# Rows of later expert tiles found while experts run, expert weights in 36 pieces, transposes one tile earlier, loops written out

## The diff under test

Routing finds the rows of the first 12 tiles only (4 lots of 3). The other 60 tiles are found in the expert stage: while tile k runs, TensorE takes two fp16 matmuls for tile k + 12, ScalarE one sign count, VectorE one or two comparisons or the writing of the slots; the expert weights' product of tile k + 1 also waits for the row found for tile k - 1. All expert weights are fetched in 36 pieces between the loads of mixing, and the constant tables behind them, still in mixing. In mixing the transposes of tile l + 1 stand ahead of the gate of tile l. The weights of tokens are computed ahead of the ranks, the experts of tiles behind the comparisons. The loops over groups of tiles on all engines are written out, so that addresses are constants. The buffer of gathered rows takes the place of the mixing stage's inputs.

```diff
+PIECES = (C + len(HC) + 2) * (E // 2)
...
                 for l in range(RX):
                     sp.dma_start(xt[:, l, :], x[l * P:(l + 1) * P, :]).then_inc(x_in[l], 16)
-                fetch(sp, 0)
-                for l in range(BODY):
-                    load(1, l)
-                fetch(sp, 1)
-                for k in range(2):
-                    sp.wait_ge(o_out[k], PAIRS // 2 * 32)
-                with sp.Fori(2, NT // BODY) as n:
+                for n in range(1, NT // BODY):
+                    if n == NT // BODY // B:
+                        for k in range(2):
+                            sp.wait_ge(o_out[k], PAIRS // 2 * 32)
                     for l in range(BODY):
                         load(n, l)
-                    fetch(sp, n)
+                        k = (n - 1) * BODY + l
+                        for piece in range(k * PIECES // (NT - BODY), (k + 1) * PIECES // (NT - BODY)):
+                            fetch(sp, piece)
+                constants(sp)
 
             @block.gpsimd
...
                 def body(n, more):
                     for l in range(BODY):
-                        transposes(n, l)
+                        if l + 1 < BODY:
+                            transposes(n, l + 1)
+                        elif more:
+                            transposes(n + 1, 0)
                         if l + LEAD < BODY:
                             project(n, l + LEAD)
                         elif more:
@@ -960,7 +964,8 @@
 
                 for l in range(LEAD):
                     project(0, l)
-                with pe.Fori(0, NT // BODY - 1) as n:
+                transposes(0, 0)
+                for n in range(NT // BODY - 1):
                     body(n, True)
                 body(NT // BODY - 1, False)
 
...
+class Picks:
...
+    TILES, LOTS0 = 3, 4
+    LOTS, RUNS, RL = ST // TILES, NT * E // P, 4
...
+    def buffers(self, m):
+        self.between = m.sb("r_between", [P, ST])
+        self.runs = m.sb("r_runs", [P, self.RUNS, P + 1], F16)
+        self.run_start = m.sb("r_run_start", [P, self.RUNS, self.LOTS])
+        self.begun = m.sb("r_begun", [P, self.RL, self.RUNS, self.TILES * P], F16)
+        self.signs = m.sb("r_signs", [P, 2, P])
+        self.balance = m.sb("r_balance", [P, self.RL, self.TILES])
...
-                sp.dma_start(tri[:], before).then_inc(const_in, 16)
-                sp.dma_start(iota[:], experts).then_inc(const_in, 16)
-                sp.dma_start(starts[:], tile_start).then_inc(const_in, 16)
-                sp.dma_start(number[:], slot_number).then_inc(const_in, 16)
-                sp.dma_start(pos[:], positions).then_inc(const_in, 16)
-                sp.dma_start(idn[:], ident).then_inc(const_in, 16)
-                sp.dma_start(first_step[:], row_step).then_inc(const_in, 16)
-                fetch(sp)
                 sp.wait_ge(weights_done, B)
...
-                def pick(n, l):
-                    k = n * RL + l
-                    pe.wait_ge(begun_done, (k + 1) * RUNS)
-                    pe.wait_ge(token_done, k + 1)
+                def pick(l):
+                    pe.wait_ge(begun_done, (l + 1) * RUNS)
                     for t in range(TILES):
                         for c in range(RUNS):
                             last = nc.tensor.matmul(picked[l][:, t * (P + 1):(t + 1) * (P + 1)],
@@ -1190,28 +1187,26 @@
                                                     start=(c == 0), stop=(c == RUNS - 1))
                     last.then_inc(pick_done, 1)
-                with pe.Fori(0, LOTS // RL) as n:
-                    for l in range(RL):
-                        pick(n, l)
+                for l in range(picks.LOTS0):
+                    pick(l)
...
+                dve.wait_ge(ratio_done, 1)
+                then(nc.vector.tensor_scalar(one_more[:], ratio[:], 1.0, None, ALU.add))
+                then(nc.vector.reciprocal(gates[:, 0, :], one_more[:]))
+                then(nc.vector.tensor_tensor(gates[:, 1, :], ratio[:], gates[:, 0, :], ALU.mult))
+                then(nc.vector.tensor_tensor(weighted[:], mask[0][:], gates[:, 0, :].unsqueeze(2).broadcast_to([P, NT, E]),
+                                             ALU.mult))
+                dve.wait_ge(both_done, 1)
+                then(nc.vector.tensor_tensor(mask[1][:], mask[1][:], gates[:, 1, :].unsqueeze(2).broadcast_to([P, NT, E]),
+                                             ALU.mult))
+                for b in range(B):
+                    t = slice(b * NB, (b + 1) * NB)
+                    nc.vector.tensor_tensor(weights[:, t, b, :], weighted[:, t, :], mask[1][:, t, :],
+                                            ALU.add).then_inc(weights_done, 1)
+
                 dve.wait_ge(ones_set, 1)
...
+                def experts_of_tiles():
+                    then(nc.vector.tensor_scalar(expert_f[:], starts[:], ends[:, 0:1], None, ALU.is_ge))
+                    for e in range(1, E - 1):
+                        then(nc.vector.scalar_tensor_tensor(out=expert_f[:], in0=starts[:], scalar=ends[:, e:e + 1],
+                                                            in1=expert_f[:], op0=ALU.is_ge, op1=ALU.add))
+                    then(nc.vector.tensor_copy(tile_expert[:], expert_f[:]))
...
-                for l in range(LEAD):
-                    begin(0, l)
-                with dve.Fori(0, LOTS // RL - 1) as n:
-                    body(n, True)
-                body(LOTS // RL - 1, False)
-                dve.wait_ge(kept, LOTS)
-                dve.wait_ge(row_kept, LOTS)
-
-
-def run_experts(nc, ident, w1, w2, b1, b2, weights_in, tile_expert, slot_token, slot_row, rows_bc, h2_dram,
+                for l in range(picks.LOTS0):
+                    begin(l)
+                experts_of_tiles()
+                for l in range(picks.LOTS0):
+                    find(l)
+                dve.wait_ge(kept, picks.LOTS0)
+                dve.wait_ge(row_kept, picks.LOTS0)
...
+        xt = mixer.ot[:].rearrange("p o g t -> p (o g t)")[:, 0:RX * ROW].rearrange("p (r n) -> p r n", n=ROW)
+        LOT, LOTS0, RUNS, PICK = picks.TILES, picks.LOTS0, picks.RUNS, HF
...
+                def pick(n, l):
+                    p = n * BODY + l
+                    lot, t = l // LOT, l % LOT
+                    pe.wait_ge(begun_done, (n * LOTS0 + lot + 1) * RUNS)
+                    for c in range(RUNS):
+                        last = nc.tensor.matmul(pz[l % 2][:, PICK:PICK + P + 1],
+                                                picks.begun[:, lot, c, t * P:(t + 1) * P], picks.runs[:, c, :],
+                                                start=(c == 0), stop=(c == RUNS - 1))
+                    last.then_inc(pick_done, 1)
...
                         turn(n, l)
+                        if more:
+                            pick(n, l)
                         if l < count - 2 or more:
                             transposes(*ahead(n, l, 2))
+                        if more:
+                            pe.wait_ge(token_done, 2 + n * BODY + l)
+                        elif l == 0:
+                            pe.wait_ge(token_done, 2 + LAST * BODY)
                         if l < count - 1 or more:
...
+                def count_rows(n, l):
+                    p = n * BODY + l
+                    act.wait_ge(pick_done, BODY + p + 1)
+                    act.wait_ge(token_done, p + 1)
+                    nc.scalar.activation(picks.signs[:, l % 2, :], pz[l % 2][:, PICK:PICK + P], ACT.Sign, scale=-1.0,
+                                         bias=picks.between[:, bass.ds(p + BODY, 1)],
...
+                        if more:
+                            count_rows(n, l)
...
+                def begin(n, lot, c):
+                    m = n * LOTS0 + lot
+                    if m + LOTS0 < picks.LOTS:
+                        dve.wait_ge(pick_done, (m + 1) * LOT)
+                        nc.vector.tensor_scalar(picks.begun[:, lot % LOTS0, c, :], picks.pos[:],
+                                                picks.run_start[:, c, m + LOTS0:m + LOTS0 + 1], None,
+                                                ALU.is_ge).then_inc(begun_done, 1)
+                def find(n, l):
+                    p = n * BODY + l
+                    lot, t = l // LOT, l % LOT
+                    dve.wait_ge(count_done, p + 1)
+                    nc.vector.scalar_tensor_tensor(out=picks.token[:, lot, t:t + 1], in0=picks.balance[:, lot, t:t + 1],
+                                                   scalar=0.5, in1=pz[l % 2][:, PICK + P:PICK + P + 1],
+                                                   op0=ALU.mult, op1=ALU.add).then_inc(token_done, 1)
+                def keep(n, lot):
+                    m = n * LOTS0 + lot
+                    at = bass.ds((m + LOTS0) * LOT, LOT)
+                    dve.wait_ge(token_done, 2 + (m + 1) * LOT)
+                    nc.vector.tensor_scalar(slot_token[:, at], picks.token[:, lot, :],
```

(164 more changed lines are left out.)

## The program it belongs to

```
h = layernorm(x) * (1 + ca) + sa
x = x + ga * attention(h)                  # 2 x 2048 tokens, width 512, 16 heads, 4 groups, causal, ALiBi
h = layernorm(x) * (1 + cb) + sb
scores = h @ gate_w.T + gate_b + bias      # 8 experts
top_scores, top_idx = top_k(scores, 2); gates = softmax(top_scores)
comb = sum(one_hot(top_idx) * gates)
h1 = silu(einsum('td,ehd->teh', h, w1) + b1)          # hidden width 352
y  = einsum('teh,edh->ted', h1, w2) + b2
return x + gb * einsum('ted,te->td', y, comb)
```

## Baseline

| what | value |
|---|---|
| time, median of 3 runs | 2017.24 us (2015.94 to 2017.76) |
| profiled execution, time and span | 2011.23 us, 2009.5 us |
| busy over the span | TensorE 94%, VectorE 74%, ScalarE 62%, GpSimd 16% |
| first residual of mixing to the last choice | 1340.6 to 1513.9 us |
| routing, first VectorE operation to the last slot row | 1515.3 to 1576.9 us |
| first gather of expert rows | 1578.8 us |
| TensorE's granted clock, 1380 to 1480 us (mixing) | 1.00 |
| the same, 1500 to 1580 us (end of mixing, routing) | 0.50 |
| the same, 1700 to 1900 us (experts) | 1.00 |
| TensorE busy, 1700 to 1900 us | 200.00 us of 200 |
| time of the 16 DMA engines in use, 1380 to 1420 us / 1520 to 1540 us | 0.72 / 1.01 |

### Its profile

How to read it: one execution, slowest core, us unless ns; L and a number is a source line. 1 busy time by engine, 2 the same in 40 slices (tenths; PEclk the granted TensorE clock), 3 DMA queues, 4 the chain that set the end, 5 groups by cost and what they waited for, 6 DMA issues and landing times. The chain is left out here.

```text
span 2009.5 us, 48582 instructions
## 1 busy us (share of the span) xinstructions
PE 1882.4 (94%) x17507; PEld 1364.0 (68%) x17508; DVE 1477.5 (74%) x3315; ACT 1245.9 (62%) x2388; POOL 315.6 (16%) x360
## 2 busy tenths in 40 slices
PE   6899899999999999999999999989983699999996
PEld 3455588888888888888888888855552455555553
DVE  3433388888888888888888888847886466666665
ACT  3334499999999999999999999931113322222221
POOL 0100000200000000000000000010000245544553
PEclk9899899999999999999999999999985799999998
DMA  8464313121122131312221312127757155545543
GB/s 284 155 195 144 94 43 101 41 63 36 46 52 52 31 72 31 73 31 52 52 52 31 73 29 64 40 89 235 231 177 223 45 93 93 94 93 96 92 90 63
DMA packets 118602, 183.10 MB, mean 91 GB/s; under 512 B 19544, under 2 KB 70744, under 8 KB 115616
## 3 DMA queue, kind: packets, MB, share of 16 engines
q1 hardware_dynamic: 76896, 94.31, 17.7%
q0 software_dynamic: 20768, 48.33, 11.9%
q10 hardware_dynamic: 20736, 37.76, 5.1%
HBM read 115.31 MB, written 65.03 MB: 90 GB/s over the span
## 5 line engine op out<-in xcount | busy, mean ns | idle before, releaser
L807 PE MATMUL a_t<-a_idn,a_xs 128*128 128x128 f32 x4352 | 630.7, 277 | 3.9 <-ACT a_pt L746 2.0
L730 ACT ACTIVATE a_xs<-a_xs,a_mn 128x1664 f32<-128x1664 f32 (+15 forms) x512 | 613.5, 1200 | 9.2 <-DVE a_mn L681 5.8
L681 DVE CUSTOM_DVE_ANT_0 a_xs<-a_s,a_dist 128x1024 f32<-128x1024 f32 (+7 forms) x512 | 497.9, 983 | 101.6 <-PE a_s L782 99.1
L807 PEld LDWEIGHTS a_t<-a_idn,a_xs 128*128 128x128 f32 x4352 | 495.0, 141 | 108.8 <-issue 49.0
L746 ACT ACTIVATE a_pt<-a_t 128x512 f32<-128x512 f32 x704 | 409.0, 595 | 83.8 <-PE a_t L807 78.6
L782 PE MATMUL a_s<-a_kp,a_qp 128*128 128x512 f32 (+3 forms) x1280 | 447.3, 415 | 8.1 <-DVE a_mn L681 3.5
L691 DVE COPY a_pt<-a_t 128x512 f32<-128x512 f32 x384 | 264.3, 688 | 58.0 <-PE a_t L807 55.9
L819 PE MATMUL a_o<-a_pt,v_all 128*32 128x128 f32 x8704 | 290.9, 275 | 0.0
L819 PEld LDWEIGHTS a_o<-a_pt,v_all 128*32 128x32 f32 x8704 | 221.9, 109 | 61.6 <-issue 47.0
L782 PEld LDWEIGHTS a_s<-a_kp,a_qp 128*128 128x128 f32 x1280 | 205.1, 192 | 26.6 <-DVE a_mn L681 21.3
L681 DVE CUSTOM_DVE_ANT_0 a_xs<-a_s,a_dist,a_mn 128x1024 f32<-128x1024 f32 (+7 forms) x256 | 207.1, 809 | 1.1 <-PE a_s L782 1.0
(11 more groups left out here) (149 smaller groups left out, 1571.2 us busy)
## 6 DMA issues: line engine op xcount, KB each, us to landing
a_qp<-q_dram SPq DMA_DIRECT2D x256, 128.0 KB, 3.3
g_wo<-x SPq DMA_DIRECT2D x32, 256.0 KB, 4.7
q_dram<-p_hi ACTq DMA_DIRECT2D x32, 256.0 KB, 2.6
q_dram<-p_lo ACTq DMA_DIRECT2D x32, 256.0 KB, 3.8
a_kp<-k_dram SPq DMA_DIRECT2D x32, 256.0 KB, 6.3
o_dram<-a_os POOLq DMA_DIRECT2D x128, 64.0 KB, 1.8
g_ot<-o_dram SPq DMA_DIRECT2D x32, 256.0 KB, 3.7
g_xt<-x SPq DMA_DIRECT2D x32, 256.0 KB, 2.7
```

The costliest lines, as they stand in the source:

```text
L681: nc.vector.tensor_tensor_reduce(out=xs[:, n % XR, r, row:row + b - a], in0=sp_ps[hs % 2][:, 0:b - a], in1=dst[:, off + a:off + b], scale= ...
L730: nc.scalar.activation(xs[:, n % XR, r, a:b], xs[:, n % XR, r, a:b], ACT.Exp, scale=-1.0, bias=mn[:, n % XR, r, 1 + small:2 + small], accu ...
L807: last = nc.tensor.transpose(bank(n, b)[:, r * P:(r + 1) * P], xs[:, n % XR, r, b * P:(b + 1) * P], idn[:])
```

## On the chip

New time over old: 1.0034, so close to no change.

The changed kernel takes 2024.01 us (median of 6 runs, 2020.34 to 2027.37), the kernel before 2017.26 us in six runs beside it: the ratio is 1.0034, with a 95% interval from 1.0021 to 1.0047. It is slower, by 0.3%. The small difference hides two large ones of opposite sign.

The account below looks back on a forecast made before the run. Each stage was bound differently: routing by a VectorE chain, mixing by VectorE before the change and a VectorE-TensorE loop after, experts by TensorE. Sum: -38 + 22 + 8 = -8 us, giving 2009 us, range 1982 to 2036.

Parts of the forecast that it names:

- Routing, -38 us: Routing: 4 lots instead of 24, no wait for tables (31 + 5 us) and the new order (2 us) save about 38 us.
- Experts, +8 us: Experts: 120 slot matmuls add to a TensorE that is busy all the time, about 8 us at full clock.
- Mixing, the loop and what constant addresses give back: Mixing: TensorE and VectorE follow each other, about 12.5 us a pair, +27 us; constant addresses give back perhaps 5.
- Mixing, the clock: Mixing: gaps might lower TensorE's granted clock to 0.50, doubling projection time: some 4 us more a pair, 2060 us.
- The rival that fell: Mixing, a follow-up's rival: 36 pieces and constants slow its inputs; pair near 13 us, kernel above 2010 us; no chance given.

## Review

### Why the prediction was wrong

It said 2009 us, faster, from four terms: -38 us in routing, +27 us in mixing for a loop between TensorE and VectorE, -5 us there for constant addresses, and +8 us in the experts. The kernel took 2024.0 us and was slower.

**The main cause of the outcome** is the order of TensorE's work in mixing. With the transposes of tile l + 1 ahead of the projection and the gate of tile l, the gate of an odd tile stands behind transposes that wait for VectorE's next norm, while VectorE, in its own order, wants that gate before it can make another norm. The two engines then take turns, and TensorE's granted clock falls behind the wait in each turn. A pair of tiles took 13.84 us instead of 10.25, mixing 215.2 us instead of 174.7, and this ate the 40.6 us that routing gave; the experts' 7.9 us were left over. With the transposes alone put back, the changed kernel took 1972.8 us instead of 2024.0 (0.9786 of the kernel before, 95% interval 0.9769 to 0.9802, instead of 1.0034); with the transposes alone moved ahead in the kernel before, that took 2066.9 us (one run) instead of 2016.2. With the transposes ahead but the gate moved before the projection the changed kernel took 1967.5 us.

**Routing, -38 us: right.** It was -40.6. Fewer lots gave 31.7 us (7.6 us for four where 24 took 39.3) and the tables that no longer had to be waited for 5.4, where 31 and 5 had been said; the other 3.5 us came with the new order.

**Experts, +8 us: right.** The stretch from the first gather to the end grew by 7.9 us, from 430.7 us, and in the traces of three more kernels with late routing (transposes put back, gate before the projection, useless matmuls in the wait) it is 436.7 to 438.8 us long. The slot matmuls are added to an engine that is busy throughout: the two of a tile put its next matmul off by 0.12 us, an estimated 7.2 us over 60 tiles.

**Mixing, the loop and what constant addresses give back: nearly right in sum.** The round was foreseen as 4.9 us on TensorE, from the waiting transposes to the end of the gate, and 7.6 us on VectorE, from its choice to its next norm: 12.5 us a pair. With useless matmuls in TensorE's wait, so that the clock stayed up, the pair took 12.16 us. The loop cost 33.1 us (198.5 us of mixing against 165.4 with the transposes put back), of which some 2 us belong to those matmuls, and all else that the change does in mixing gave 9.3 us (165.4 against 174.7): +23.8 us, where +22 had been forecast. Most of the 9.3 us is probably the written-out loops, though no run changes them alone: with the transposes put back a pair takes 9.7 us on the mean of six, instead of 10.4 in the kernel before. Both parts were larger than said; that their errors nearly cancel is luck.

**Mixing, the clock: the step that failed.** The fall of the granted clock was named as the strongest way to a slower kernel, at 4 us a pair, but the sum put it at nothing, and no reason was given. It happened in every turn of the loop: between 1373 and 1526 us TensorE waited twelve times, 2.54 to 2.86 us each, and in the pair at 1402 us the granted clock behind the wait was 0.50 (1.2 GHz) from 1402.14 to 1405.00 us and 1.00 (2.4 GHz) from 1406.00 us on. Matmul records of the projection between 1395 and 1530 us, min, median, max ns:

```profile
L933 PE MATMUL g_pp<-g_wo,g_ot x159: 592/592/1062, 1394.7 to 1529.8; 128*128 128x512 f32 x159
```

So one projection in two took 4.63 to 5.29 us instead of 3.60. In the pair at 1402 us that is 1.65 us, less than half of what had been feared, because the clock was low for some 3 us only and not for the whole pair; but over mixing it came to 16.7 us, and with useless matmuls in the wait the kernel took 2006.4 us instead of 2024.0. The sum with that term is 2009 + 17 = 2026 us, near the time measured. The trace of the kernel before did not show it at this place, where its waits were 1.43 us at most and the clock stayed at 1.00. It did show it at the end of mixing, where TensorE has no projections left: after waits of 2.13 us (to the gate of 1493.84) and 1.02 us (to the transposes of 1495.92) the granted clock was 0.50 from 1496 us on.

The Trainium skill, "TensorE: Matmul & The Clock Gate", section "What's actually happening", says that the array's clock has two levels, 1.2 and 2.4 GHz, by how busy it has been. The trace fits: the matmul records of one kind go from 592 to 1062 ns, and the granted clock was 1.00 or 0.50; the values from 0.56 to 0.83 are means of windows in which it changed.

**The rival that fell:** the finer fetch of expert weights during mixing does not slow it. With the transposes put back and the same 36 pieces the DMA engines' share was 1.04 from 1400 to 1480 us, at 349 GB/s, and the pair still took 9.7 us.

Open: the 2.3 us by which the first residual came later in the changed kernel. It came at 1343.6 to 1344.3 us in the four variants, in the one profile of the kernel before at 1340.6. The latest of them, 1344.3, is the kernel before with the transposes alone moved ahead, in which everything ahead of mixing is as it was. So the difference needs nothing of the change; it may be one between executions.

### To carry to other kernels

When work is moved ahead in the order of one engine, follow the moved item's wait to the engine that releases it. Then ask which later item of the first engine that second engine needs before its next release. Where there is such an item, the times of the two engines add up, where before they overlapped. Put the short work that another engine waits for (a gate of 0.95 us) right behind its inputs, and the long work (a projection of 3.60 us) after it. A new wait on TensorE can cost twice, as the wait and as the slower matmuls behind it: here waits of 2.5 us did, one in each pair of tiles, and waits of up to 1.43 us did not.

### Not expected of the hardware

Matmuls with no use made the kernel some 17 us faster (2006.4 against 2024.0 us), because they kept the granted clock at 1.00 where a wait of 2.5 us had stood.

Written-out loops were worth more than forecast. The kernel before has the last group of its mixing loop written out, and its two pairs there take 9.60 and 9.57 us, where the six from 1407 to 1469 us in the rolled loop take 10.4 on the mean. The operations of VectorE are the same; the gaps between them are shorter.

```profile
1489.74 0.69 DVE L979 TENSOR_TENSOR g_xt<-g_pp,g_xt 128x512 f32<-128x512 f32 x1
...
1499.31 0.68 DVE L979 TENSOR_TENSOR g_xt<-g_pp,g_xt 128x512 f32<-128x512 f32 x1
```

It is so in its routing too: the same four operations of a lot, from the start of the first to that of the last, span 0.72 us in the rolled loop (1542.20 to 1542.92 us) and 0.51 us where they are written out (1574.52 to 1575.03 us).
